# Query parts moved earlier on ScalarE and on GpSimd in an attention layer

## The diff under test

On ScalarE the copy of the high query part (`hi_parts` with `qf` and `qst`) moves from behind exp unit 3 to directly behind the evacuation of the weighted values, ahead of exp unit 2. On GpSimd the subtraction of the low query part stands behind two of the four gather copies instead of behind three.

```diff
@@ gpsimd, period @@
-                        gather(loaded, 0, 3)
+                        gather(loaded, 0, 2)
                     if stacked.exists():
                         s = stacked.place % 2
                         pool.wait_ge(qhi_ready, stacked.total(1, 1))
@@
                                            qst[:, :, :, 0:C], ALU.subtract).then_inc(qst_ready, 1)
                     if loaded.exists():
-                        gather(loaded, 3, 1)
+                        gather(loaded, 2, 2)
@@ scalar, period @@
                         nc.scalar.activation(ysb[:, :, :], P_Y[:, 0:2 * TOK], ACT.Copy).then_inc(y_ready, 1)
+                    if stacked.exists():
+                        hi_parts(stacked, qf[stacked.place % 2], qf_ready, qst, q_turned, 3, qhi_ready)
 
                     if t.exists():
                         exp_unit(t, 2)
@@
                     if t.exists():
                         exp_unit(t, 3)
-                    if stacked.exists():
-                        hi_parts(stacked, qf[stacked.place % 2], qf_ready, qst, q_turned, 3, qhi_ready)
                     if stacked.exists():
                         k_part(stacked, 1)
```

## The computation

```python
h = einsum('bsk,ek->bse', patches(x), tok_w) + tok_b       # 128 images, 196 tokens, 128 channels
y = layernorm(h)
xg = y.reshape(b, p, 8, 16)                                 # 8 heads, 16 channels each
q, k, v = (einsum('bphc,hec->bhpe', xg, w) for w in (wq, wk, wv))
attn = softmax(einsum('bhie,bhje->bhij', q, k) * SCALE)
out = einsum('bhij,bhje->bhie', attn, v)
h = h + relu(batchnorm(project(out)))                       # statistics over all images
h = h + ffn(layernorm(h))
```

## Where the time went without the edit

| what | value |
|---|---|
| time, median of 3 runs | 1622.67 us (1621.97 to 1624.06) |
| profiled execution, its own time | 1633.67 us |
| profiled span | 1631.9 us |
| TensorE matmul, busy in the span | 96% |
| VectorE, ScalarE, GpSimd busy | 72%, 72%, 60% |
| TensorE busy from 800 to 1200 us | 400.00 us |
| granted clock from 800 to 1200 us | 1.00 of full |
| one period (two successive starts of the second scores, 808.20 and 817.95) | 9.75 us |
| value evacuation `ysb` on ScalarE in this period | 808.33 to 808.83 us |

### One profiled run, no edit

How to read it: one execution, slowest core, us unless ns; L and a number is a source line. 1 busy time by engine, 2 the same in 40 slices (tenths; PEclk the granted TensorE clock), 3 DMA queues, 4 the chain that set the end, 5 groups by cost and what they waited for, 6 DMA issues and landing times. The chain is left out here.

```text
span 1631.9 us, 53361 instructions
## 1 busy us (share of the span) xinstructions
PE 1571.9 (96%) x15534; PEld 1204.8 (74%) x15534; DVE 1175.0 (72%) x3481; ACT 1173.3 (72%) x2754; POOL 986.5 (60%) x1555
## 2 busy tenths in 40 slices
PE   4899999999999999999999999999999959999998
PEld 3777777777777777777777777777777628888887
DVE  1477777777777777777777777777777638888886
ACT  0378787777777787877777777778777636666665
POOL 4566666666666666666666666666665216666664
PEclk8799999999999999999999999999999759999999
DMA  7656666666666666666666666666665002333332
GB/s 163 138 121 140 132 135 135 133 139 131 133 136 132 138 134 132 135 135 132 140 133 132 135 134 137 135 131 134 135 133 98 7 26 80 94 89 93 89 93 69
DMA packets 257684, 195.49 MB, mean 120 GB/s; under 512 B 25520, under 2 KB 257328, under 8 KB 257648
## 3 DMA queue, kind: packets, MB, share of 16 engines
q1 hardware_dynamic: 257648, 195.05, 56.9%
HBM read 91.39 MB, written 25.69 MB: 72 GB/s over the span
## 5 line engine op out<-in xcount | busy, mean ns | idle before, releaser
L499 DVE TENSOR_REDUCE rmax<-bank 98x2 f32<-98x392 f32 x1024 | 527.8, 556 | 179.9 <-PE bank L641 179.6
L391 ACT ACTIVATE probs<-bank 98x392 f32<-98x392 f32 x1024 | 489.7, 491 | 100.6 <-PE bank L649 100.5
L313 POOL COPY xcol<-xin 96x392 f32<-96x392 f32 x512 | 426.1, 862 | 18.6 <-DMA xin<-in_x 11.2
L684 PE MATMUL bank<-xstep,w_embed 128*128 128x196 f32 x1536 | 365.7, 348 | 11.5 <-DMA xstep<-xcol 9.5
L641 PEld LDWEIGHTS bank<-kT,qT 64*98 64x98 f32 x2048 | 221.8, 162 | 164.2 <-issue 131.8
L641 PE MATMUL bank<-kT,qT 64*98 64x196 f32 x2048 | 312.1, 273 | 3.1 <-ACT probs L391 1.8
L649 PE MATMUL bank<-qT,kT 64*98 64x196 f32 x2048 | 309.3, 274 | 0.3
L623 PE MATMUL bank<-probs,vpad 98*32 98x196 f32 x4096 | 281.5, 347 | 0.0
L684 PEld LDWEIGHTS bank<-xstep,w_embed 128*128 128x128 f32 x1536 | 251.1, 193 | 13.2 <-issue 8.0
L649 PEld LDWEIGHTS bank<-qT,kT 64*98 64x98 f32 x2048 | 218.5, 163 | 5.5 <-ACT probs L391 2.8
L401 ACT ACTIVATE qT<-bank 128x392 fp32r<-128x392 f32 x256 | 127.3, 497 | 74.6 <-PE bank L633 66.5
(11 more groups left out here) (99 smaller groups left out, 2732.4 us busy)
## 6 DMA issues: line engine op xcount, KB each, us to landing
xin<-in_x SPq DMA_DIRECT2D x384, 196.0 KB, 3.4
xstep<-xcol SPq DMA_DIRECT2D x768, 98.0 KB, 2.8
h_spill<-hT SPq DMA_DIRECT2D x128, 98.0 KB, 1.8
hin<-h_spill SPq DMA_DIRECT2D x64, 196.0 KB, 2.5
out<-fin SPq DMA_DIRECT2D x64, 196.0 KB
qT<-mT SPq DMA_DIRECT2D x128, 6.1 KB
oT<-in_L_tok_w SPq DMA_DIRECT2D x1, 384.0 KB, 3.2
oT<-in_L_attn_wo SPq DMA_DIRECT2D x1, 256.0 KB, 3.1
```

The costliest lines, as they stand in the source:

```text
L313: pool.tensor_copy(xcol[a.place % 2][:, per * j:per * j + per, :], columns[:, per * j:per * j + per, :]).then_inc(gathered, 1)
L391: nc.scalar.activation(probs[u // 2 % 2][:, e::2, :], P_SC[e][0:HALF, 0:2 * TOK], ACT.Exp)\
L499: nc.vector.reduce_max(rmax[a.place % 2][:, it, first:first + 2], P_MAX[u % 2][0:HALF, 0:2 * TOK].rearrange("p (q j) -> p q j", q=2), AX.X)\
L684: i = nc.tensor.matmul(P_EMB[:, 0:TOK].rearrange("p (f i) -> p f i", f=SPLIT), w_embed[:, step, :], xstep[a.place % 2][:, c, :, col:col + ...
```

## On the chip

Change in run time: +2.0%.

| | time, median | lowest to highest |
|---|---|---|
| before | 1623.37 us (4 runs) | 1621.97 to 1633.2 |
| with the change | 1659.04 us (4 runs) | 1652.33 to 1662.7 |

The ratio is 1.0202, with a 95% interval of 1.015 to 1.0254: the kernel is slower. The medians lie 35.7 us apart, but single runs of either kernel fall into two groups some 7 to 11 us apart with the mean granted clock of TensorE over the run (near 0.97 and near 0.98 of full), and most runs of the two kernels come from different groups. The step at like clock is some 27 to 30 us. The two profiled spans agree: 1660.9 - 1631.9 = 29.0 us.

What follows compares the result with a forecast made beforehand. A nearly full TensorE, taking work in fixed order, was the bound in the attention phase. Net 0.34 - 0.06 = 0.28 us per image over about 125 images gave 35 us; with a little off, 1655 us, between 1639 and 1663.

Steps and rivals of the forecast that it cites:

- The main cause: Attention phase: the moved query copy delays the first key copy on ScalarE, and TensorE's second key transposes wait, losing 0.34 us per image.
- The size of the shift: First key copy on ScalarE: the query copy's 0.52 us, less 0.18 us of waiting for input, makes it 0.34 us later.
- What comes back: Query transposes on TensorE: their wait for the low-part subtraction vanishes, winning only some 0.06 us in each image.
- The time: Whole kernel: 1655 us predicted, between 1639 and 1663, with a 0.88 chance of slower.
- may make up some of the wait: TensorE's queue: it may recover some of the wait, so a little, of no stated size, was taken off.
- GpSimd's move: GpSimd: the low-part subtraction only moves, adding no work; the last gather copies have over a microsecond to spare.
- The later exp units: Exp units 2 and 3 on ScalarE: they come later, but the scores that follow are moved by the same 0.34 us.
- The strongest rival: TensorE: longer subtraction wait than 0.06 us, key transposes overlapping embedding matmuls; 0.1 us per image won, 1611 us; faster 0.07.

## Looking back

### Why the prediction was right, and where a term was off

**The main cause, as forecast.** The change makes the kernel slower because ScalarE's copy of the high query part, put ahead of exp unit 2, delays the first copy of transposed keys out of the shared PSUM bank, and TensorE may not write the second key half there before that copy is done. TensorE loses 0.33 us in each image: it loads the second half of the key transposes 1.98 us behind the start of the second scores in place of 1.65. With the whole change kept and only the key copy put ahead of exp unit 2, the transposes were back at 1.65 us and the kernel took 1607.59 us, against 1659.04 us with the change and 1624.07 us for the kernel before. ScalarE works its list in order, and so does TensorE with its matmuls, so a shift on one became a wait on the other. There was no room on TensorE's side to begin with: in the kernel before, too, these transposes loaded 0.05 us behind the end of the copy (809.85 and 809.80). The Trainium skill, in "PSUM — Partial Sum Buffer", section "Engine vs sequencer instructions", says the same of the queues: those of ScalarE, VectorE and GpSimd are strict first in, first out, and matmuls start and complete in program order. The traces here agree: TensorE's weighting and scores, which did not need the late key half, stood behind it all the same, and the third scores began 2.90 us behind the second ones (815.58 - 812.68) in place of 2.57 (810.77 - 808.20).

**The size of the shift, right.** The prediction took 0.52 us of ScalarE time for the moved copy less 0.18 us that the key copy had waited for its own input anyway, hence 0.34 us; 0.33 was measured. The moved copy still took 0.52 us from start to start (813.21 to 813.73), and the key copy's own wait for its input vanished. The figures of the Trainium skill would say much the same: "ScalarE: Activation LUTs", section "What ACT_TABLE_LOAD costs", gives 186 ns + 0.833 ns for each element of a partition, and some 93 ns of overlap between instructions in a row, so an estimate of 613 - 93 = 520 ns for 512 elements and 513 - 93 = 420 ns for 392. The traces show 0.52 and 0.37 to 0.40 us from start to start, and median durations of 622 to 632 and some 498 ns in the kernels before and with the change.

**What comes back, mis-sized.** The prediction gave the vanished wait for the query subtraction 0.06 us; it gave back 0.11. The step that was off is the one which took the two transposes ahead to "end at about 811.50", that is their start at 811.31 plus the 0.20 us of their load row, as the earliest time for the next ones. The next load starts before the end shown for the one ahead: with no wait between, the query transposes load 0.14 us behind the start of these two, not 0.20. Before, 0.25 us lay between the two starts, so 0.11 us of it was wait. The net is 0.33 - 0.11 = 0.22 us, not 0.28; the period grew by 0.23 us, which makes 29 us over 125 images, not 35.

**The time.** The forecast of 1655 us lies within 4 us of the median of 1659.04, but that is partly luck. The sum had given 35 us, the forecast took something off because TensorE's queue "may make up some of the wait", and no run showed the queue make up anything: the 0.33 us lost and the 0.11 us gained account for the period within 0.01 us. Between runs at the same mean granted clock of TensorE the step is 27 to 30 us, which would have given 1650 to 1653 us from the median of 1622.67 that the forecast started from. The median came out above that, as three of its four runs had the lower granted clock (0.971 to 0.972, 1658.96 to 1662.7 us), while the three runs that the forecast started from, 1621.97 to 1624.06 us, lie where 19 runs of that kernel have the higher one. So two errors nearly cancelled: a step that was too large, and a starting time that was some 10 us under the runs of before at the lower clock.

**GpSimd, right.** The prediction gave GpSimd's move no cost, with over a microsecond to spare for what stands behind it. With that move alone the kernel took 1623.93 us, ratio 0.9991 (0.9957 to 1.0025), and the period was 9.76 us as before. With ScalarE's move alone it took 1661.5 us, and the period was 9.99 us, as with both moves together. The subtraction was in time behind three gather copies as well: it ended at 817.83 and the query transposes loaded at 818.62.

**The later exp units, right.** The prediction said that exp units 2 and 3 may come later at no cost. With the key copy put ahead of exp unit 2, that unit began 0.90 us behind the start of the query copy in place of 0.52, and the period fell to 9.65 us. The strongest rival had been a gain of 0.1 us in each image, if the wait for the query subtraction was longer than 0.06 us and the later key transposes cost nothing. The first condition was met, with 0.11 us, and the second was not, with 0.33 us lost. Its size was right: 9.76 - 9.65 = 0.11 us is what the early query copy brings once the key copy is out of its way. (Over 125 images 0.1 us is 12.5 us, so the rival's time is 1610 us, not 1611.)

**A delay without the moved copy.** Exp unit 3 put ahead of the key copy in the kernel before made the key transposes 0.20 us later, gave back the same 0.11 us, lengthened the period by 0.10 us, and took 1644.84 us, ratio 1.012 (1.0067 to 1.0173), 12.4 us more than the kernel before at like clock. So the time follows the key copy's delay and not the place of the query copy.

### What to carry to other kernels

Before you move work forward on an engine that isn't full, look at what it now stands ahead of, and find the first of those that the full engine waits for: here an engine that is busy 72% of the time still cost 0.33 us of every 9.8 us, since it stood idle for only 0.18 us ahead of a copy that TensorE waits for. Read this room from the start of that copy and from what ended its idle time. Then put the moved work behind the copy, or the copy first: the same moves with one pair of instructions swapped turned a loss of 2% into a gain of 1%. For the cost of an instruction in a dense stretch take the distance of two starts in a stretch without a wait, and not its duration.

### What the runs showed of the hardware that was not expected

The distance between the two groups of runs lies where the first phase ends. In the six profiled runs, the time from the last key high-part copy to the last evacuation of weighted values, in which the last images drain, goes with the mean granted clock of the run:

| kernel | mean granted clock | drain, us |
|---|---|---|
| before | 0.968 | 1323.7 - 1284.2 = 39.5 |
| the change | 0.971 | 1353.1 - 1312.4 = 40.7 |
| exp unit 3 ahead of the key copy | 0.971 | 1335.1 - 1297.0 = 38.1 |
| ScalarE's move alone | 0.980 | 1344.3 - 1314.7 = 29.6 |
| GpSimd's move alone | 0.987 | 1309.2 - 1280.2 = 29.0 |
| key copy ahead of exp unit 2 | 0.987 | 1295.8 - 1266.8 = 29.0 |

The two sets lie 8.5 to 11.7 us apart. These are the stretches around the drain in the profiled run of before (busy us of PE, PEld, DVE, ACT and POOL with their counts, then granted clock, DMA share, GB/s):

```profile
1260.00:1280.00 20.00, 19.51 (x223) 14.41 (x219) 15.00 (x42) 16.32 (x39) 6.69 (x14) 1.00 0.11 23
1280.00:1300.00 20.00, 18.23 (x164) 11.70 (x166) 11.55 (x30) 12.68 (x29) 3.22 (x8) 0.66 0.01 2
1300.00:1320.00 20.00, 19.56 (x144) 9.53 (x136) 4.91 (x13) 10.30 (x25) 0.20 (x1) 0.50 0.01 2
1320.00:1340.00 20.00, 8.46 (x46) 4.09 (x38) 6.78 (x16) 5.46 (x11) 3.46 (x6) 0.50 0.16 41
```

and these in that with GpSimd's move alone:

```profile
1260.00:1280.00 20.00, 18.95 (x218) 13.40 (x217) 15.31 (x43) 16.38 (x38) 6.37 (x14) 1.00 0.04 12
1280.00:1300.00 20.00, 16.94 (x208) 10.19 (x208) 12.30 (x31) 14.91 (x35) 2.24 (x5) 1.00 0.01 3
1300.00:1320.00 20.00, 9.44 (x94) 4.60 (x86) 6.56 (x11) 7.70 (x20) 0.82 (x2) 0.78 0.08 21
```

In the first run the granted clock fell from 1.00 to 0.50, that is from 2.4 to 1.2 GHz, early in the drain, and TensorE did 144 matmuls in 19.56 us of busy time from 1300 to 1320. In the second it held 1.00 through the stretch from 1280 to 1300, with 208 matmuls in 16.94 us. TensorE was busy for 19.51 of 20 us in the stretch before the fall in the first run, and for 18.95 us in the same stretch of the second. Why the clock fell early in one run and late in the other wasn't tried.
